# Three stages of a four-layer decoder: a triangular inverse by 64x64 blocks, quantised feed-forward work moved between VectorE and ScalarE, and experts whose first weights are the held operand

### What does this kernel compute?

```python
A = jnp.einsum('bnihd,bnjhd->bnij', Kb, K)
T0 = jnp.eye(C, dtype=x.dtype) - jnp.tril(A, -1)
...
T = jax.lax.fori_loop(1, C, body, T0)      # row by row: the inverse of a unit triangular matrix
W = jnp.einsum('bnij,bnjhd->bnihd', T, Kb)
U = jnp.einsum('bnij,bnjhd->bnihd', T, Vb)
```

```python
def _weight_quant(w):
    scale = 1.0 / jnp.clip(jnp.mean(jnp.abs(w)), 1e-05)
    wq = jnp.clip(jnp.round(w * scale), -1.0, 1.0) / scale
...
def _act_quant(x):
    scale = 127.0 / jnp.clip(jnp.max(jnp.abs(x), axis=-1, keepdims=True), 1e-05)
    xq = jnp.clip(jnp.round(x * scale), -128.0, 127.0) / scale
...
gate = jax.nn.silu(_bitlinear(x, w_gate))
up = _bitlinear(x, w_up)
return _bitlinear(gate * up, w_down)
```

```python
h = jnp.einsum('th,ehi->tei', xt, W1) + b1
h = jax.nn.gelu(h, approximate=False)
o = jnp.einsum('tei,eih->teh', h, W2) + b2
y = jnp.einsum('te,teh->th', gates, o)
```

### What was edited?

- Inverse: the two chunks of a tile are kept as 64x64 blocks, one in partitions 0 to 63 and one in 64 to 127, without the zeros between them. So a group holds eight tiles in the 512 columns of a bank instead of four, all 16 tiles go through the levels in one round, and each product is two of 64x64. TensorE turns tile n + 1 before it multiplies tile n. The products with the inverse are split in the same way.
- Quantised feed-forward: its weights are loaded during the cross-attention before it. Scaling and the rounding addition of weights and of hidden values move from VectorE to ScalarE, as do the scaled copy of the result (the residual is added by GpSimd); the up product is no longer scaled before the row's maximum. The silu and the product with up are one instruction of 1024 columns instead of two of 512, and TensorE's order in the loop is another.
- Experts: VectorE copies the first weights of a tile's expert (128 x 2048 values) to a fixed place, `W1t`, whose 128x128 pieces are held by TensorE while the 128 tokens are moved, so that the hidden values come out turned. The copy of the hidden values from PSUM and their eight transposes go.

The core of the diff:

```diff
 def L1_xattn(nc, K, w):
+    hold_ffn_weights(nc, K)
...
+        K.late_count += 16 * 3
         with phase(nc, K.sems, "done relued masked") as (block, s):
+            @block.sync
+            def _(sp):
+                issue_ffn_weights(sp, K, w)
+
...
-        H = K.XT[0][:, 0, 0:INTER]
-        HT = K.XT[1][:, 0, 0:INTER].rearrange("p (m t) -> p m t", m=IC)
+        HT = K.XT[1].rearrange("p c t -> p (c t)")[:, 0:3 * INTER].rearrange("p (q m t) -> p q m t", q=3, m=IC)
+        W1t = K.XT[0].rearrange("p c t -> p (c t)")[:, 0:EW]
...
-                def up(i, q, part, at):
+                def up(i, q):
                     pe.wait_ge(s["x_out"], i * 3 + q + 2)
-                    pe.wait_ge(s["h_out"], i * 6 + 2 * q + part + 1)
-                    for k in range(DC):
-                        ins = pe.matmul(K.bank[part][:], XgT[:, q, k, :], W1[:, bass.ds(at + (k * INTER + part * BLK), BLK)], start=(k == 0), stop=(k == DC - 1))
-                    ins.then_inc(s["h_done"], 1)
-
-                def turn_h(i, q, part):
-                    pe.wait_ge(s["h_out"], i * 6 + 2 * q + part + 3)
-                    pe.wait_ge(s["gelu_done"], i * 6 + 2 * q + part + 1)
-                    for m in range(HALF):
-                        c = part * HALF + m
-                        ins = pe.transpose(K.bank[2 + part][:, m * P:(m + 1) * P], H[:, c * P:(c + 1) * P], K.ident[:])
-                    ins.then_inc(s["turned"], 1)
+                    pe.wait_ge(s["w_set"], i * 3 + q + 1)
+                    for part in range(2):
+                        pe.wait_ge(s["gelu_done"], i * 6 + 2 * q + part + 1)
+                        for m in range(HALF):
+                            for k in range(DC):
+                                ins = pe.matmul(K.bank[2 * q + part][:, m * P:(m + 1) * P], W1t[:, k * INTER + (part * HALF + m) * P:k * INTER + (part * HALF + m + 1) * P],
+                                                XgT[:, q, k, :], start=(k == 0), stop=(k == DC - 1))
+                        ins.then_inc(s["h_done"], 1)
 
                 def down(i, q, at):
-                    pe.wait_ge(s["y_out"], i * 3 + q + 1)
+                    pe.wait_ge(s["y_out"], i * 3 + q + 3)
                     for c in range(IC):
                         if c % HALF == 0:
-                            pe.wait_ge(s["gelu_done"], i * 6 + 2 * q + c // HALF + 3)
-                        ins = pe.matmul(K.bank[4 + q][:, 0:D], HT[:, c, :], W2[:, bass.ds(at + c * D, D)], start=(c == 0), stop=(c == IC - 1))
+                            pe.wait_ge(s["gelu_done"], i * 6 + 2 * q + c // HALF + 7)
+                        ins = pe.matmul(K.bank[6][:, 0:D], HT[:, q, c, :], W2[:, bass.ds(at + c * D, D)], start=(c == 0), stop=(c == IC - 1))
                     ins.then_inc(s["down_done"], 1)
 
                 def tile(i, q, ahead):
 
-                    nq, ni = (q + 1) % 3, (i if q < 2 else i + 1)
-                    at_next = expert(ni, nq) if ahead >= 1 else None
                     if ahead >= 1:
-                        up(ni, nq, 0, at_next)
-                    turn_h(i, q, 0)
-                    if ahead >= 1:
-                        up(ni, nq, 1, at_next)
-                    turn_h(i, q, 1)
+                        nq, ni = (q + 1) % 3, (i if q < 2 else i + 1)
+                        up(ni, nq)
                     if ahead >= 2:
                         turn_x(i if q < 1 else i + 1, (q + 2) % 3)
                     down(i, q, expert(i, q))
...
-                def h_out(i, q, part):
-                    dve.wait_ge(s["turned"], i * 6 + 2 * q + part + 1)
-                    dve.wait_ge(s["h_done"], i * 6 + 2 * q + part + 1)
-                    dve.tensor_copy(H[:, part * BLK:(part + 1) * BLK], K.bank[part][:]).then_inc(s["h_out"], 1)
-
-                def hidden_out(i, q):
-                    h_out(i, q, 0)
+                def weights(i, q):
                     at = dve.value_load(w_at[0:1, 1, bass.ds(i * 3 + q, 1)], min_val=0, max_val=(EXPERTS - 1) * IC)
                     dve.tensor_scalar(bt[:, q], b1[:, bass.ds(at, IC)], 0.0, None, ALU.add).then_inc(s["b_set"], 1)
-                    h_out(i, q, 1)
+                    at = dve.value_load(w_at[0:1, 0, bass.ds(i * 3 + q, 1)], min_val=0, max_val=(EXPERTS - 1) * EW)
+                    dve.wait_ge(s["h_done"], i * 6 + 2 * q + 2)
+                    dve.tensor_scalar(W1t, W1[:, bass.ds(at, EW)], 0.0, None, ALU.add).then_inc(s["w_set"], 1)
 
                 def tile(i, q, ahead):
-                    if ahead >= 1:
-                        hidden_out(i if q < 2 else i + 1, (q + 1) % 3)
                     if ahead >= 2:
-                        x_out(i if q < 1 else i + 1, (q + 2) % 3)
-                    dve.wait_ge(s["down_done"], i * 3 + q + 2)
+                        nq, ni = (q + 2) % 3, (i if q < 1 else i + 1)
+                        x_out(ni, nq)
+                        weights(ni, nq)
+                    dve.wait_ge(s["down_done"], i * 3 + q + 4)
                     dve.wait_ge(stored[q], i * 16 + 16)
-                    dve.tensor_copy(Yt[:, q], K.bank[4 + q][:, 0:D]).then_inc(s["y_out"], 1)
+                    dve.tensor_copy(Yt[:, q], K.bank[6][:, 0:D]).then_inc(s["y_out"], 1)
...
+                act.sem_inc(s["gelu_done"], 6)
+                act.sem_inc(s["down_done"], 3)
+                act.sem_inc(s["h_done"], 2)
                 with act.Fori(0, TURNS) as i:
                     for q in range(3):
+                        act.wait_ge(s["down_done"], i * 3 + q + 1)
+                        act.wait_ge(s["b_set"], i * 3 + q + 1)
                         for part in range(2):
-                            act.wait_ge(s["down_done"], i * 3 + q + 1)
-                            act.wait_ge(s["b_set"], i * 3 + q + 1)
-                            act.wait_ge(s["turned"], i * 6 + 2 * q + part + 3)
+                            act.wait_ge(s["h_done"], i * 6 + 2 * q + part + 3)
                             for m in range(HALF):
                                 c = part * HALF + m
-                                ins = act.activation(HT[:, c, :], K.bank[2 + part][:, m * P:(m + 1) * P], ACT.Gelu, bias=bt[:, q, c:c + 1])
+                                ins = act.activation(HT[:, q, c, :], K.bank[2 * q + part][:, m * P:(m + 1) * P], ACT.Gelu, bias=bt[:, q, c:c + 1])
                             ins.then_inc(s["gelu_done"], 1)
...
+def issue_ffn_weights(sp, K, w):
+    for i, n in enumerate(("L1f_Wg", "L1f_Wu", "L1f_Wd")):
+        sp.dma_start(K.held_W[i][:], w[n].rearrange("p c n -> p (c n)")).then_inc(K.late, 16)
...
-            W = [sbuf(inside, nc, f"W{n}", [P, n_w // P]) for n in "gud"]
...
-            with phase(nc, K.sems, "loaded summed total stepped constant quantised turned out") as (block, s):
-                @block.sync
-                def _(sp):
-                    for i, n in enumerate(("L1f_Wg", "L1f_Wu", "L1f_Wd")):
-                        sp.dma_start(W[i][:], w[n].rearrange("p c n -> p (c n)")).then_inc(s["loaded"], 16)
...
+                    act.wait_ge(K.late, K.late_count)
                     for i in range(3):
                         act.activation(junk[:], W[i][:], ACT.Abs, accum_out=wsc[:, i, 0:1]).then_inc(s["summed"], 1)
                         act.drain()
+                    act.wait_ge(s["constant"], 2)
                     for t in range(NT):
                         act.wait_ge(s["turned"], t + 1)
                         act.activation(XqT[:, :, t * P:(t + 1) * P], K.bank[1 + t % 4][:].bitcast(BF16)[:, 0:D].rearrange("p (c k) -> p c k", c=2),
                                        ACT.Copy).then_inc(s["out"], 1)
-                    act.wait_ge(s["constant"], 1)
+                        if t in (4, 7, 10):
+                            i = (t - 4) // 3
+                            act.wait_ge(s["scale_done"], 1)
+                            act.activation(W[i][:], W[i][:], ACT.Identity, bias=plus_round[:, 0:1], scale=wsc[:, i, 2:3]).then_inc(s["rounded"], 1)
                     for i in range(3):
-                        act.wait_ge(s["stepped"], i + 1)
+                        act.wait_ge(s["clipped"], i + 1)
                         act.activation(Wq[i][:], W[i][:], ACT.Identity, bias=minus_round[:, 0:1])
 
                 @block.tensor
...
+                    def clip(i):
+                        dve.wait_ge(s["rounded"], i + 1)
+                        dve.tensor_scalar(W[i][:], W[i][:], ROUND + 1.0, ROUND - 1.0, ALU.min, ALU.max).then_inc(s["clipped"], 1)
...
-                    for i in range(3):
-                        dve.tensor_scalar(W[i][:], W[i][:], wsc[:, i, 2:3], 1.0, ALU.mult, ALU.min)
-                        dve.drain()
-                        dve.tensor_scalar(W[i][:], W[i][:], -1.0, ROUND, ALU.max, ALU.add).then_inc(s["stepped"], 1)
...
+                def silu(t):
+                    act.wait_ge(s["gate_done"], t + 1)
+                    if t >= 2:
```

(215 more changed lines are left out.)

155 lines of the change are left out of this document (60 added, 95 removed).

### What did one profiled run look like?

One profiled execution on the slowest core, in us unless ns is written; L12 is line 12 of the kernel. 1 busy time (PEld: TensorE's weight loads), 2 busy tenths in 40 slices (PEclk: granted clock), 3 DMA queues, 4 the chain that ended last, 5 costly groups with the idle time before them and its releaser, 6 DMA issues. The chain is left out here.

```text
span 3624.5 us, 51880 instructions
## 1 busy us (share of the span) xinstructions
PE 2943.0 (81%) x17269; PEld 1737.0 (48%) x17301; DVE 1991.3 (55%) x4847; ACT 1545.3 (43%) x4324; POOL 698.7 (19%) x753
## 2 busy tenths in 40 slices
PE   6485796763899999757986999998988969959993
PEld 3471464231455555324654555445533445636672
DVE  6446576352588777476844664245632657732223
ACT  4211495231577777344133553225621238813331
POOL 3200102011212210000201662025600112301113
PEclk9587898876999999878988999999999989959996
DMA  1000002001000000100001001000000000050112
GB/s 66 1 1 0 14 2 77 0 6 58 1 2 2 2 2 12 47 1 12 2 15 37 1 1 57 0 6 1 1 26 12 6 21 2 2 218 33 33 32 77
DMA packets 34785, 80.38 MB, mean 22 GB/s; under 512 B 8577, under 2 KB 23570, under 8 KB 30450
## 3 DMA queue, kind: packets, MB, share of 16 engines
q1 hardware_dynamic: 29746, 64.61, 4.9%
q0 software_dynamic: 4368, 11.93, 1.1%
q10 hardware_dynamic: 432, 0.80, 0.1%
HBM read 63.31 MB, written 14.02 MB: 21 GB/s over the span
## 5 line engine op out<-in xcount | busy, mean ns | idle before, releaser
L2388 ACT ACTIVATE scores<-scores,min 128x128 f32<-128x128 f32 (+7 forms) x256 | 198.7, 776 | 86.0 <-DVE min L2371 81.8
L2369 DVE TENSOR_SCALAR zero_marks<-psum 128x128 f32<-128x128 f32 (+7 forms) x256 | 192.2, 751 | 66.3 <-PE psum L2301 64.2
L2371 DVE CUSTOM_DVE_ANT_0 scores<-psum,zero_marks 128x128 f32<-128x128 f32 (+7 forms) x256 | 194.0, 758 | 29.9 <-issue 0.9
L2308 PE MATMUL psum<-ident,scores 128*128 128x128 f32 x1152 | 172.7, 277 | 16.7 <-ACT probsT L2405 13.7
L2405 ACT ACTIVATE probsT<-psum 128x128 f32<-128x128 f32 (+7 forms) x256 | 163.2, 637 | 32.0 <-PE psum L2308 30.9
L3620 PE MATMUL psum<-Hn,W 128*128 128x512 f32 x384 | 169.5, 604 | 8.7 <-PEq L415 8.7
L1583 ACT ACTIVATE XT<-psum,b_of_tile 128x128 f32<-128x128 f32 x312 | 89.1, 369 | 170.7 <-PE psum L1493 170.7
L2308 PEld LDWEIGHTS psum<-ident,scores 128*128 128x128 f32 x1152 | 123.2, 141 | 56.0 <-issue 29.7
L1485 PE MATMUL psum<-W,x_gatheredT 128*128 x312 | 148.3, 598 | 1.7 <-DVE x_gatheredT L1540 1.7
L2298 PE MATMUL psum<-XT,Q_heads 64*128 64x512 f32 x256 | 143.7, 641 | 0.0
L3478 POOL TENSOR_TENSOR probs<-probs,stat 128x512 f32<-128x512 f32 (+1 forms) x128 | 123.4, 988 | 100.7 <-DVE stat L3442 98.3
(11 more groups left out here) (616 smaller groups left out, 7085.2 us busy)
## 6 DMA issues: line engine op xcount, KB each, us to landing
W<-in_L3f_W SPq DMA_DIRECT2D x16, 1024.0 KB, 22.8
L3f_y_rows<-y SPq DMA_DIRECT2D x39, 128.0 KB, 1.7
L0f_rows<-Xtok SPq DMA_DIRECT2D x2, 2048.0 KB, 7.7
W<-in_L0f_W SPq DMA_DIRECT2D x3, 1152.0 KB
early_weights<-in_L2f_Wqkv SPq DMA_DIRECT2D x2, 1536.0 KB
W<-in_L2f_W SPq DMA_DIRECT2D x2, 1536.0 KB
XT<-in_xT SPq DMA_DIRECT2D x1, 2048.0 KB, 10.1
Xtok<-in_xtok SPq DMA_DIRECT2D x1, 2048.0 KB
```

The costliest lines, as they stand in the source:

```text
L2308: ins = pe.transpose(turned[:, kt * P:(kt + 1) * P], Sc[:, i % ROT, kt * P:(kt + 1) * P], K.ident[:])
L2369: dve.tensor_scalar(zero[:, i % 2, 0:n], sc(i)[:, 0:n], 0.0, -NEG, ALU.is_equal, ALU.mult)
L2371: dve.tensor_tensor_reduce(Sc[:, i % ROT, 0:n], sc(i)[:, 0:n], zero[:, i % 2, 0:n], 1.0, -NEG, ALU.add, ALU.min, low[:, i % ROT:i % ROT + ...
L2388: act.activation(p, p, ACT.Exp, bias=low[:, i % ROT:i % ROT + 1], scale=-1.0, accum_out=sums[:, u % 2, h:h + 1]).then_inc(s["exp_done"], 1)
```

### How fast was the old version?

| | |
|---|---|
| time, median of 3 runs | 3610.42 us (3603.55 to 3622.34) |
| profiled execution, its time and its span | 3626.32 us, 3624.5 us |
| busy: TensorE, VectorE, ScalarE, GpSimd | 81%, 55%, 43%, 19% of the span |
| inverse, 138 to 276 us | TensorE busy 101.77 us, VectorE 58.34, ScalarE 21.51; granted clock 0.78 |
| products with the inverse, 276 to 310 us | TensorE busy 34.00 us, VectorE 11.08, ScalarE 9.55; granted clock 0.91 |
| quantised feed-forward, preparation, 1524 to 1566 us | TensorE busy 11.90 us, VectorE 22.14, ScalarE 22.01; granted clock 0.51 |
| quantised feed-forward, tile loop, 1566 to 1660 us | TensorE busy 58.95 us, VectorE 81.90, ScalarE 35.61; granted clock 0.88 |
| experts, 3248 to 3556 us | TensorE busy 306.35 us, VectorE 89.32, ScalarE 103.36; granted clock 0.99 |

### Did it help?

New time over old: 0.9668, so faster.

| | before | after |
|---|---|---|
| time, median (us) | 3611.0 (3603.55 to 3622.34) | 3495.36 (3492.35 to 3497.62) |
| span of the profiled execution | 3624.5 | 3495.6 |
| inverse: first transpose to first product behind it | 131.2 | 63.4 |
| of that: turning and chunk products / levels and masks | 54.2 / 77.0 | 21.7 / 41.7 |
| products behind it, to the first product with `chunk_select` | 42.1 | 40.2 |

The ratio of the times is 0.9668, 95% interval 0.965 to 0.9685. In the two traces the parts above give 67.8 + 1.9 + 38.6 + 20.2 = 128.5 us of the 128.9 between the spans; the profiled execution of before is one of the longer ones (3626.3 us, 15.3 above the median), the one of after took 3497.4 us, 2.0 above its median. Between the inverse and the feed-forward the two traces differ by 0.1 us (1208.7 and 1208.8).

The account below looks back on a forecast made before the run. A different engine was taken to set the pace in each of three stages: TensorE, ScalarE and VectorE chained in the inverse, VectorE in the feed-forward loop, TensorE in the experts. 44 + 39 + 29 = 112 us from 3610 gave 3500, range 3465 to 3540.

Parts of the forecast that it names:

- the inverse with the products behind it: First of three changed stages: turning 27 us less, levels 15, masks 6, split products perhaps 4 more; net 44 less.
- the feed-forward: Quantised feed-forward: weight wait gone and rounding overlapped, 11 us less; tile loop 5.79 to 4.0 us, 28 less; 39 in all.
- the experts: Experts' loop, TensorE never idle: turned hidden tiles go, 128-wide products cost 0.12 more; 0.75 x 39 = 29 us less.
- what a 64x64 product costs: Inverse levels: 0.04 to 0.055 us a record, 192 records 7 to 10 us a level; 0.11 in the slower case.
- Levels and masks together: Inverse: levels run once instead of twice, 5 x 3 = 15 us less; one set of masks less exposed, 6 us.
- The turning: Inverse: products wait for their copy; turning the next tile meanwhile takes 3.62 us a tile to about 1.9, 27 us less.
- The split products behind the inverse: Products behind the inverse, split in the same way: may cost 4 us; 8 in the slower case.
- the weight copy: Experts: about 1.25 us, hides behind down products of 3.4; in TensorE's path it would cost 39 x 1.5 = 58 more.

### Why the time fell as forecast, and where the terms were off

**Outcome.** The kernel went from 3611.0 to 3495.4 us; 3500 was forecast, and the way was right. But it is a sum of terms two of which missed, in opposite ways: the inverse with the products behind it was put at 44 us and gave 67 (by undoing it) to 70 (by the traces), the feed-forward at 39 and gave 37 to 39, the experts at 29 and gave 20. That the total came within 5 us is partly luck: the misses cancel in part, and the three gains measured one by one, 124.3 us, are more than the 115.6 between the medians, with runs of before that spread over 20 us. The causes, by undoing one part of the change at a time: with the old inverse alone the kernel took 3562.0 us (66.6 more), with the old feed-forward 3532.6 (37.3 more), with the old experts 3515.75 (20.4 more). The inverse is the main cause of the gain.

**The step that missed: what a 64x64 product costs.** The levels of the inverse now run once, with half the vector work, but with twice as many TensorE products. The forecast priced a record (a float32 product has two) at 0.04 to 0.055 us, from another place in the kernel where products 32 columns wide go to four column groups of the array at 0.04 each. Measured: 0.029 us (32 records in 0.93 us), so a level takes 6.27 us, hardly more than the 6.11 of each of the two levels it replaces (for the two 11.6 was put and 12.2 measured, and the 192 records of the new one at the forecast's price are 7.7 to 10.6 us, not the 7 to 10 that it gave). Levels and masks together went from 77.0 to 41.7 us, 35 less where 21 had been forecast. That the price hangs on the order of the products was shown by issuing the same ones in another: first the eight of the half in partitions 0 to 63, then the eight of the other, so that neighbours use the same quarter of the array. A record then took 0.084 us, a level 16.08, and the kernel 45.9 us more. So in the levels the narrow blocks pay only because products of the two halves take turns; in the other order levels and masks take 87.6 us, more than the 77.0 of the 128-wide ones with their zeros.

That products which take turns run two at a time is the reading that fits. A record of 64 columns would take 0.055 us by an estimate (half of the 0.11 of a 128-wide one), and two at once 0.028 each; 0.029 was measured. The products behind the inverse, which move 512 columns either way, bear it out. First of before, then of after:

```profile
284.58 1.12 PE L3046 MATMUL psum<-beta_k_v,T_transposed 128*128 128x512 f32 x2
...
285.64 1.04 PE L3054 MATMUL psum<-k_products,chunk_of_wide 128*32 128x512 f32 x2
```

```profile
214.04 1.08 PE L3109 MATMUL psum<-beta_k_v,T_transposed 64*64 64x512 f32 x4
```

Two records of 128 rows take 1.06 us from start to start; four of 64 rows, two for each half, hold TensorE for 1.08 us with their end, no longer.

The Trainium skill, page "TensorE: Matmul & The Clock Gate", section "Packing small matmuls — row/col tiling", says that products on different tiles of the array run at the same time, and that a weight load is pulled ahead of running products where it goes to other rows of the array or to the background weight buffer. The measured 0.084 against 0.029 us, by order alone, agrees with the first. It is 2.9 times, more than the two that two quarters at once would give: products in the same quarter take 0.029 us longer than that estimate of 0.055. Weight loads that overlap less may be the reason; no run here separates the two.

**The turning: about the right size, by a reading that was wrong.** The forecast said that TensorE waits for ScalarE's copy in each tile and that turning the next tile meanwhile would bring 3.62 us a tile down to about 1.9, 27 us in all. It was 1.20 us for most tiles, and the turning as a whole fell from 54.2 to 21.7 us, 32 less. But of the 3.62 us TensorE waited only 0.69 for the copy; the 3.02 us of which the forecast speaks is ScalarE's own wait, in which TensorE works. In the kernel before:

```profile
157.25 1.22 PE L2958 MATMUL psum<-kT 128*128 128x128 f32 x4 [0.69 <-ACT kT L2988]
```

Closing that wait alone leaves 2.93 us, 16 x 0.69 = 11 us in all. The rest came from two things that the forecast left out, so that its 27 us were near is luck. One is the narrower chunk products: with the tile ahead taken away and 64-wide products kept, a tile took 2.85 us at the same clock of 0.50, 0.77 less than 3.62. The other is TensorE's clock. With the old turning the granted clock was 0.50 (1.2 GHz) for the first eight tiles in one execution and for four in another, and tiles then cost 3.62 us, or 2.28 at full clock (2.4 GHz). With a tile ahead TensorE has no wait for the copy once the turning runs, and the clock rose 6 us after its start. With the tile ahead taken away, TensorE waited 0.69 us of each 2.85, the clock stayed at 0.50 through all sixteen tiles, and the kernel took 21.3 us more. So closing waits of 11 us gave 21.3 us, about twice their length. Keeping TensorE busy with idle work ahead of the old turning changed nothing (3564.0 against 3562.0 us): after 4.71 us of standing still the clock was back, 0.51 in the turning. The same page, in its section on the clock gate, says that a monitor sets TensorE's clock by how busy it has been of late; by that rule the change from 0.50 to 1.00 is due to the waits, and these traces agree.

The same thing is left in the changed kernel: behind the 4.50 us in which TensorE waits for masks ahead of the levels the granted clock is 0.50 until 178 us, and the first four sets of 32 records take 6.3 us where four at full clock take 3.7.

**The split products behind the inverse** were feared to cost 4 us; the stage got 1.9 us shorter (42.1 to 40.2). Four records of 64 rows take no longer there than two of 128, as shown above.

**The feed-forward** came out as forecast. In the preparation 11.13 us of waiting for weights went, and 35.4 became 25.4 us (11 forecast, 10 measured); in the loop a tile went from 5.79 to 3.84 us (4.0 forecast), now with 3.81 us of work on ScalarE. The weights are loaded during the attention before, which took as long as ever: the stretch that it lies in, from the end of the inverse's stages to the feed-forward, took 1208.7 us before and 1208.8 after.

**The experts: nearly right in the loop, wrong at the head.** A tile went from 7.98 to 7.30 us on average, 0.68 less (0.75 forecast). Two tiles in three take 7.32 to 7.33 us and the third 7.24; what the 0.08 us are is open. The forecast said that the weight copy would hide behind the down products, and in the loop it does, if narrowly: it ends 0.3 us before the up products start. The first two tiles have no down products to hide behind. Up products start 7.8 us after the list of tokens is ready instead of 5.2; TensorE then waits another 2.90 us ahead of the second tile, and the first two sets of up products take 6.63 and 5.25 us instead of 3.73, with a granted clock of 0.67 and 0.90 in the two stretches, where the old kernel's head had 0.78 and 1.00. From the list to the turning of the third tile's input it is 22.6 us instead of 16.2, 6.4 lost. The 36 tiles behind that gave 24.6 us and the end of the stage 2.0: 24.6 + 2.0 - 6.4 = 20.2.

### What carries over to other kernels?

A block-diagonal product on 128 partitions can be split into two 64x64 ones and then takes about half of TensorE's time (0.93 us for eight tiles, where four took 0.89), but only if products of the two halves alternate in issue order: look at the start-to-start time of records, here 0.029 against 0.084 us. Where another engine and TensorE wait for each other in turn, take TensorE's own wait for the price (0.69 us here, not the other engine's 3.02), and look at the granted clock of the stretch: short waits in each tile can hold all of TensorE's work at half speed, so that removing them gives more than their length. And a transfer or copy that hides in the steady loop has to be priced for the first turns by itself.

### What did the runs show of the hardware?

- A 64x64 float32 product costs 0.084 us a record when its neighbours use the same quarter of TensorE's array and 0.029 when they alternate between opposite quarters. A 128x128 one costs 0.11.
- With TensorE idle 0.69 us in every 2.85 us, the granted clock stayed at 0.50 for all 45.6 us of the turning. With the same work and no such gap it was 1.00 after 6 us. With 0.69 in 3.62 it rose after four tiles in one execution and not within the first eight in two others. At 1.34 us a tile this may be part of why the old kernel's times spread over 20 us (3603 to 3624) and the changed one's over 5 (3492 to 3498). It can't be all: with the old inverse alone the four runs spread over 11 us, but with the old feed-forward alone too, and with the old experts alone over 2.
- After 21.6 us of work at a granted clock of 1.00, 4.71 us of standing still were enough to bring it back: it was 0.50 from 0.2 us after work began again. The 4.50 us of waiting for masks in the changed kernel did the same.
